# A new order for one step of a fused embedding, attention and linear kernel on one core

## The chip, the cores and the metric

One core of a Trainium2 chip runs the whole program. The metric is device time in microseconds (us). PE is TensorE, ACT is ScalarE, DVE is VectorE, POOL is GpSimd, and SP is the engine that issues most of the DMAs.

## The reference, cut to what matters

For 32 sequences of 512 tokens, and all in float32:

```python
x   = emb_table[ids] * sqrt(128) + positions          # 512 tokens x 128 channels
x   = x.T                                             # 128 x 512
xc  = conv(x, conv_w, taps=3, causal) + conv_b        # 128 x 512
y0  = [x;  spos0.T @ softmax(x,  over channels)]      # 256 x 512
y1  = [xc; spos1.T @ softmax(xc, over channels)]      # 256 x 512
h   = [y0; y1]                                        # 512 x 512
h   = h + attention(layernorm(h))                     # one head, width 512
h   = h + ternary_linear(layernorm(h))                # weights cut to -s, 0, s
```

## The kernel before

**Data.** One sequence is a tile of 512 rows in four blocks of 128: x, its extension, the convolution, its extension (`X_BLK`, `XEXT_BLK`, `CONV_BLK`, `CEXT_BLK`). Every large product is split in float16: each operand is a high part (`_hi`, written by ACT) and the rest (`_lo`, written by DVE or POOL), so that a product is three matmuls (`split_product`, L511), or two where the right side is the ternary matrix. A product of 128 rows is one "tile" of 12 matmuls (8 for the linear layer, `ffn`). Query and key weights are merged in the prologue, so a sequence needs four tiles each of `queries`, `scores`, `attend` and `values`, and four of `ffn`. The operands that must be turned are turned by DMA transposes on SP (`turn_p`, `turn_n`, `turn_n2`, `turn_sel`), a high and a low one for each tile.

**The step.** Each engine runs its own `step(b, p)`, written out by hand, 33 times with b from -1; in a step four sequences are at work: scores, exponentials, `attend` and second layer norm of b; `ffn` of b-1; `queries` and `values` of f = b+1; convolution, both extensions and first layer norm of g = b+2; embedding, its turn through DRAM (`spill_x`, `move_x`) and its channel softmax of e = b+3. The order inside a step is nothing but the order in which the calls stand; engines meet at semaphores. `p` picks one of two buffers for `h` and `res`.

**PE.** In `step` (L638): four score tiles, the convolution of g (9 matmuls), ffn tiles 0 and 1, the first extension (3 matmuls, L537 to L539) with four transposes (L546), ffn tiles 2 and 3, four query tiles, the second extension, four attend tiles, four value tiles. Convolution and both extensions write the same PSUM bank `fr[0]`, so the first extension waits for `h_conv_ready`, that is for ACT's copy of the convolution (`store_conv`, L748). Score, ffn, query, attend and value tiles go round five banks, and each waits for the reader of the tile that stood in its bank: exponentials (`prob_ready`), `add_ffn` (`y_ready`), `query_rest` (`q_split`), `add_attention` (`h1_ready`), `value_rest` (`v_split`).

**ACT.** `step` (L855) starts with `store_x` (L741, L744: x of g into `x_hi` and `h`), then for each score tile `score_exp` (L813) and `prob_half` (L820), with the channel softmax of e between; after the fourth come `store_conv`, `store_ext` (L754), the second channel softmax, `query_half` (L802), the first layer norm (`ln1_guess`, four `ln1_normalise` L778, `n_half` L785) and, tile by tile, the second one (`ln2_guess` L759 and L761, `ln2_normalise` L791, `n2_half` L798), last `value_half` (L807).

**DVE.** `step` (L1153): `x_rest` (L976, the low part of x of g), `embed` (L935), `channel_shift` (L954, L959), four `score_shift` (L1030, L1032, L1035) with `turn_x` (L942) and `channel_softmax` (L966, L968, L970) between, layer norm statistics of the blocks of `h` (L980), `add_ffn` (L1074), `query_row_term` (L1010), `query_rest` (L1016), `add_attention` (L1045) with `ln2_stats` (L1052, L1055) and `ln2_scale` (L1062 to L1068), `ln1_scale` (L993 to L1002) behind the first of them, `value_rest` (L1022).

**POOL.** `step` (L466): `add_ffn_bias` (L454, a wait before each of its four adds), `p_rest` (L429), `sel_rest` (L415), `gather` (L406), `add_attention_bias` (L446, four adds behind a single wait: all four stores of sequence b-1 must have landed, since `res` is reused), `n_rest` (L422), `n2_rest` (L436).

**SP.** `step` (L339): eight transposes of P, `spill_x`, stores 0 and 1 of sequence b-1, `turn_sel(g, 1)`, stores 2 and 3, `move_x`, `turn_sel(e, 0)`, then sixteen transposes for the two layer norms.

## Time and profile before

| | |
|---|---|
| median of 3 runs | 1820.08 us (1819.59 to 1820.11) |
| profiled execution, its own time | 1823.54 us |
| its span, first to last instruction | 1821.7 us |
| PE busy | 1722.1 us, 95% of the span |
| DVE busy | 1255.0 us, 69% |
| POOL busy | 993.3 us, 55% |
| ACT busy | 910.0 us, 50% |
| chain that ended last, by engine | PE 36%, ACT 21%, DVE 17%, issue 15% |

Busy time says how long an engine had work in it. The chain that ended last is followed back from the last instruction, at each step to what released it. A PE record ends by a model (0.38 us after its start for a matmul of 512 columns, while the next one starts 0.216 us after it), so that PE's lost time is best read from starts: a gap between two starts of more than 0.216 us.

### The profile page before, as it was taken

The page shows a single profiled execution, that of the slowest core. Times are in us where ns is not written, and L with a number is a line of the kernel's source. Part 1 is how long each engine was busy: PE and PEld are TensorE (multiplying, and loading weights), DVE is VectorE, ACT ScalarE, POOL GpSimd, SP SyncE. Part 2 cuts the span into 40 slices and gives each one's busy share as a digit, 9 for nine tenths or more (in the row PEclk, how much of TensorE's full clock was granted, in tenths as well). Part 3 has the DMA queues.
Part 4 walks back from the last instruction along what each step waited for, and adds up shares of the span by engine and source line. Part 5 has one row for each costly group of instructions (what it writes and reads, how often), then busy time and mean ns, then how long its engine had stood idle before and what let it go on. Part 6 is the DMA issues. An engine that isn't in the chain of part 4 may idle for free.

```text
span 1821.7 us, 28651 instructions
## 1 busy us (share of the span) xinstructions
PE 1722.1 (95%) x7898; PEld 783.9 (43%) x7898; DVE 1255.0 (69%) x2940; ACT 910.0 (50%) x1771; POOL 993.3 (55%) x874
## 2 busy tenths in 40 slices
PE   7798999999999999999999999999999999999996
PEld 3344444444444444444444444444444444444442
DVE  4777676777776777767677767677777677776653
ACT  2345555445555544554544555544555554555532
POOL 3345655556655556555556555555665555655532
PEclk8999999999999999999999999999999999999998
DMA  6235344444334445434444434444434444544333
GB/s 189 63 75 109 81 103 104 102 108 117 86 94 104 103 101 121 95 86 104 103 101 115 106 81 103 104 101 109 116 85 95 104 101 103 122 90 87 85 72 90
DMA packets 537060, 183.16 MB, mean 101 GB/s; under 512 B 494656, under 2 KB 511552, under 8 KB 537024
## 3 DMA queue, kind: packets, MB, share of 16 engines
q1 hardware_dynamic: 532928, 174.34, 40.8%
q0 software_dynamic: 4096, 8.40, 2.0%
q8 instruction: 16, 0.26, 0.1%
q14 instruction: 20, 0.16, 0.0%
HBM read 23.21 MB, written 41.94 MB: 36 GB/s over the span
## 4 chain that ended last, share of the span: by engine, by line
PE 36%; ACT 21%; DVE 17%; issue 15%; SPq 1%; ACTq 1%; DVEq 0%; DMA 0%
PE mm L515 9%; PE mm L513 9%; PE mm L514 9%; ACT w_sb L791 5%; ACT n L778 4%; PE mm L580 4%; PE mm L581 3%; DVE s_max L1030 3%; DVE xe L935 3%; ACT v_hi L807 2%; ACT n_hi L785 2%; ACT w_sb L813 2%; ACT rstd L759 2%; ACT n_hi L798 1%; DVE ch_sum L966 1%
## 5 line engine op out<-in xcount | busy, mean ns | idle before, releaser
L422 POOL TENSOR_TENSOR n_lo<-n,n_hi 128x512 f16<-128x512 f32 x128 | 145.7, 1161 | 237.5 <-ACT n_hi L785 237.5
L429 POOL TENSOR_TENSOR w_sb<-w_sb 128x512 f16<-128x512 f32 x128 | 151.3, 1182 | 165.0 <-ACT w_sb L820 165.0
L436 POOL TENSOR_TENSOR n_lo<-w_sb,n_hi 128x512 f16<-128x512 f32 x128 | 148.4, 1159 | 147.0 <-ACT n_hi L798 147.0
L580 PE MATMUL mm<-tern,n2t_hi 128*128 128x512 f16 x512 | 195.6, 382 | 14.1 <-DMA n2t_lo<-n_lo 14.1
L513 PE MATMUL mm<-vo_hi,nt_hi 128*128 128x512 f16 x512 | 194.8, 380 | 3.3 <-DVE q_lo L1016 3.3
L581 PE MATMUL mm<-tern,n2t_lo 128*128 128x512 f16 x512 | 195.6, 382 | 0.0
L813 ACT ACTIVATE w_sb<-mm,s_bias 128x512 f32<-128x512 f32 x128 | 87.4, 683 | 215.8 <-DVE s_bias L1035 215.8
L513 PE MATMUL mm<-v_hi,pt_hi 128*128 128x512 f16 x512 | 194.1, 379 | 0.9 <-DVE res L1074 0.9
L515 PE MATMUL mm<-vo_hi,nt_lo 128*128 128x512 f16 x512 | 194.8, 380 | 0.0
L514 PE MATMUL mm<-vo_lo,nt_hi 128*128 128x512 f16 x512 | 194.6, 380 | 0.0
L513 PE MATMUL mm<-nt_hi,m_hi 128*128 128x512 f16 x512 | 194.6, 380 | 0.0
L514 PE MATMUL mm<-nt_lo,m_hi 128*128 128x512 f16 x512 | 194.6, 380 | 0.0
L515 PE MATMUL mm<-nt_hi,m_lo 128*128 128x512 f16 x512 | 194.5, 380 | 0.0
L513 PE MATMUL mm<-nt_hi,q_hi 128*128 128x512 f16 x512 | 194.0, 379 | 0.0
L514 PE MATMUL mm<-nt_lo,q_hi 128*128 128x512 f16 x512 | 194.0, 379 | 0.0
L515 PE MATMUL mm<-nt_hi,q_lo 128*128 128x512 f16 x512 | 194.0, 379 | 0.0
L514 PE MATMUL mm<-v_lo,pt_hi 128*128 128x512 f16 x512 | 194.0, 379 | 0.0
L515 PE MATMUL mm<-v_hi,pt_lo 128*128 128x512 f16 x512 | 194.0, 379 | 0.0
L802 ACT ACTIVATE q_hi<-mm,q_bias 128x512 f16<-128x512 f32 x128 | 87.9, 687 | 207.3 <-PE mm L515 207.3
L1022 DVE TENSOR_TENSOR v_lo<-mm,v_hi 128x512 f16<-128x512 f32 x128 | 82.7, 686 | 123.1 <-ACT v_hi L807 123.1
L1016 DVE SCALAR_TENSOR_TENSOR q_lo<-mm,q_bias,q_hi 128x512 f16<-128x512 f32 x128 | 92.9, 747 | 100.9 <-ACT q_hi L802 100.9
L406 POOL DMA_INDIRECT gathered_sb<-in_emb,idx x128 | 123.3, 963 | 58.6 <-issue 32.6
(129 smaller groups left out, 3418.1 us busy)
## 6 DMA issues: line engine op xcount, KB each, us to landing
out_h<-res SPq DMA_DIRECT2D x64, 256.0 KB, 2.3
out_h<-w_sb SPq DMA_DIRECT2D x64, 256.0 KB, 2.3
x_turn<-x_blk SPq DMA_DIRECT2D x32, 256.0 KB, 2.6
x_t<-x_turn SPq DMA_DIRECT2D x128, 64.0 KB, 2.0
w_sb<-in_w_qkv SPq DMA_DIRECT2D x8, 256.0 KB, 4.6
gathered_sb<-in_emb,idx POOLq DMA_INDIRECT x128
nt_hi<-n_hi SPq DMA_TRANSPOSE x128, 2.3
nt_lo<-n_lo SPq DMA_TRANSPOSE x128, 2.3
```

The source lines that it names most:

```text
L406: nc.gpsimd.indirect_dma_start(out=gathered_sb[:, c, :], out_offset=None, in_=emb, in_offset=bass.IndirectOffsetOnAxis(ap=idx[:, c:c + 1], ...
L422: nc.gpsimd.tensor_tensor(out=n_lo[:, j, :], in0=n[:, j, :], in1=n_hi[:, j, :], op=ALU.subtract).then_inc(n_split, 1)
L429: nc.gpsimd.tensor_tensor(out=p_lo[:, j, :], in0=prob[:, j, :], in1=p_hi[:, j, :], op=ALU.subtract).then_inc(p_split, 1)
L436: nc.gpsimd.tensor_tensor(out=n2_lo[:, j, :], in0=n2[:, j, :], in1=n2_hi[:, j, :], op=ALU.subtract).then_inc(n2_split, 1)
L513: nc.tensor.matmul(dst[:, :], a_hi(c), b_hi(c), start=(c == 0), stop=False)
L514: nc.tensor.matmul(dst[:, :], a_hi(c), b_lo(c), start=False, stop=False)
L515: last = nc.tensor.matmul(dst[:, :], a_lo(c), b_hi(c), start=False, stop=(c == NT - 1))
L580: nc.tensor.matmul(dst[:, :], n2t_hi[:, c, half(j)], tern[:, c, :], start=(c == 0), stop=False)
L581: last = nc.tensor.matmul(dst[:, :], n2t_lo[:, c, half(j)], tern[:, c, :], start=False, stop=(c == NT - 1))
L791: nc.scalar.activation(n2[:, j, :], res[p][:, j, :], ACT.Identity, bias=rstd2[:, 4, j:j + 1], scale=rstd2[:, 3, j:j + 1]).then_inc(n2_read ...
L813: nc.scalar.activation(prob[:, j, :], mm[SCORE_BANK[j]][:, :], ACT.Exp, bias=s_bias[:, j:j + 1], scale=SCALE, accum_out=p_sum[:, j:j + 1]) ...
L1016: nc.vector.scalar_tensor_tensor(out=q_lo[:, j, :], in0=mm[QUERY_BANK[j]][:, :], scalar=q_bias[:, j:j + 1], in1=q_hi[:, j, :], op0=ALU.add ...
```

## The change

No instruction is added, removed or resized, and no buffer changes; what changes is the order of the calls within `step` on all five engines, and that x of a sequence is prepared a step earlier, with one such preparation (sequence 1) added to the prologue in exchange.

PE: the convolution opens the step, its extension and the transposes stand between the second and third score tile, the second extension stands before the last query tile.

```diff
                 f, g, o = b + 1, b + 2, 1 - p
-                if S:
-                    for j in range(NT):
-                        scores(b, p, j)
                 if TW:
                     convolution(g)
+                if S:
+                    scores(b, p, 0)
+                    scores(b, p, 1)
+                if TW:
+                    extension(g, 0)
+                    conv_transpose(g, p)
+                if S:
+                    scores(b, p, 2)
+                    scores(b, p, 3)
                 if G:
...
                     ffn(b - 1, 1)
-                if TW:
-                    extension(g, 0)
-                    conv_transpose(g, p)
-                if G:
                     pe.wait_ge(prob_ready, 4 * b + 2)
...
                     queries(f, o, 2)
+                if TW:
+                    extension(g, 1)
+                if QV:
                     if G:
...
                     queries(f, o, 3)
-                if TW:
-                    extension(g, 1)
                 if S:
```

ACT: `store_conv` opens the step, `store_ext` and the second channel softmax stand between the exponentials, `store_x` is called for e behind the third `ln2_guess`, and the first layer norm's guess stands before the last `query_half`.

```diff
             sel_half(1, 0)
+            store_x(1, 1)
             store_ext(0, 0, 1)
...
                 if TW:
-                    store_x(g, p)
+                    store_conv(g, p)
                 if S:
...
                     prob_half(b, 1)
-                if FR:
-                    sel_half(e, 0)
+                if TW:
+                    store_ext(g, p, 0)
+                    channel_exp(g, 1)
                 if S:
...
                     prob_half(b, 2)
-                    score_exp(b, 3)
-                    prob_half(b, 3)
                 if TW:
-                    store_conv(g, p)
-                    store_ext(g, p, 0)
-                    channel_exp(g, 1)
                     sel_half(g, 1)
+                if S:
+                    score_exp(b, 3)
+                    prob_half(b, 3)
+                if FR:
+                    sel_half(e, 0)
                 if QV:
-                    for j in range(NT):
-                        query_half(f, j)
+                    query_half(f, 0)
+                    query_half(f, 1)
+                    query_half(f, 2)
                 if TW:
...
                     ln1_guess(g)
+                if QV:
+                    query_half(f, 3)
+                if TW:
                     for j in range(NT):
                         ln1_normalise(g, p, j)
+                    n_half(g, 0)
+                    n_half(g, 1)
                 if S:
...
                 if TW:
-                    n_half(g, 0)
-                    n_half(g, 1)
+                    n_half(g, 2)
                 if S:
...
                 if TW:
-                    n_half(g, 2)
                     n_half(g, 3)
...
                     ln2_guess(b, 2)
+                if FR:
+                    store_x(e, 1 - p)
+                if S:
                     ln2_normalise(b, p, 2)
```

DVE: `x_rest` is called for e, before the last `add_attention`; the statistics of `h`, the channel softmax of g and the score shifts interleave anew; the four `add_ffn` come together; `ln1_scale` comes right behind the last statistics, ahead of the last `query_rest`.

```diff
             channel_softmax(1, 0)
+            x_rest(1)
             dve.wait_ge(h_ext_ready, 2)
...
                 f, g, e, o = b + 1, b + 2, b + 3, 1 - p
-                if TW:
-                    x_rest(g)
                 if FR:
                     embed(e)
-                    channel_shift(e, 0)
+                if TW:
+                    dve.wait_ge(h_conv_ready, g + 1)
+                    ln1_stats(p, X_BLK)
+                    ln1_stats(p, CONV_BLK)
                 if S:
...
                 if FR:
+                    channel_shift(e, 0)
                     turn_x(e)
...
                     score_shift(b, 1)
-                if FR:
-                    channel_softmax(e, 0)
-                if S:
-                    score_shift(b, 2)
-                if TW:
-                    ln1_stats(p, X_BLK)
-                if S:
-                    score_shift(b, 3)
-                if TW:
-                    dve.wait_ge(h_conv_ready, g + 1)
-                    ln1_stats(p, CONV_BLK)
-                if G:
-                    add_ffn(b - 1, o, 0)
-                    add_ffn(b - 1, o, 1)
                 if TW:
...
                     ln1_stats(p, XEXT_BLK)
-                if G:
-                    add_ffn(b - 1, o, 2)
+                if S:
+                    score_shift(b, 2)
                 if TW:
                     channel_softmax(g, 1)
+                if S:
+                    score_shift(b, 3)
+                if FR:
+                    channel_softmax(e, 0)
                 if G:
-                    add_ffn(b - 1, o, 3)
+                    for j in range(NT):
+                        add_ffn(b - 1, o, j)
                 if QV:
...
                         query_row_term(f, j)
-                    for j in range(NT):
+                    for j in range(NT - 1):
                         query_rest(f, j)
...
                     ln1_finish_stats(g)
+                    ln1_scale(g)
+                if QV:
+                    query_rest(f, NT - 1)
                 if S:
...
                     ln2_stats(b, p, 0)
-                if TW:
-                    ln1_scale(g)
-                if S:
                     add_attention(b, p, 1)
...
                     ln2_stats(b, p, 2)
+                if FR:
+                    x_rest(e)
+                if S:
                     add_attention(b, p, 3)
```

POOL and SP, in this order:

```diff
                     p_rest(b, 1)
-                if FR:
-                    sel_rest(e, 0)
-                if S:
                     p_rest(b, 2)
+                if TW:
+                    sel_rest(g, 1)
+                if S:
                     p_rest(b, 3)
+                if FR:
+                    sel_rest(e, 0)
                 if more:
                     gather(e + 1)
-                if TW:
-                    sel_rest(g, 1)
                 if QV:
...
                     n_rest(g, 1)
+                    n_rest(g, 2)
                 if S:
...
                 if TW:
-                    n_rest(g, 2)
                     n_rest(g, 3)
```

```diff
                     spill_x(e)
+                if TW:
+                    turn_sel(g, 1)
                 if G:
...
                     store(b - 1, 1 - p, 1)
-                if TW:
-                    turn_sel(g, 1)
+                if FR:
+                    move_x(e)
                 if G:
...
                 if FR:
-                    move_x(e)
                     turn_sel(e, 0)
...
                     turn_n(g, p, 1)
+                    turn_n(g, p, 2)
                 if S:
...
                 if TW:
-                    turn_n(g, p, 2)
                     turn_n(g, p, 3)
```

The rows below are the order in which each program holds its instructions, with the line numbers of its own version (those of the changed kernel are up to 14 higher). ISA and REGISTER_ALU rows are waits and their register work.

**SP, middle of a step.** Before, from behind the first two stores of b-1 (sel_t is the turned channel softmax, out_h a store, x_t the x transfers):

```order
L266 REGISTER_ALU
L269 ISA
L271 DMA_TRANSPOSE sel_t_hi<-sel_n_hi 128x4x128
L274 DMA_TRANSPOSE sel_t_lo<-sel_n_lo 128x4x128
L310 REGISTER_ALU
L311 ISA
L311 DMA out_h<-res 128x512
L310 REGISTER_ALU
L311 ISA
L311 DMA out_h<-res 128x512
L253 ISA
L262 DMA x_t<-x_turn 32x4x128 x4
```

The same place in the changed kernel:

```order
L275 DMA_TRANSPOSE sel_t_lo<-sel_n_lo 128x4x128
L311 ISA
L312 ISA
L312 DMA out_h<-res 128x512
L311 REGISTER_ALU
L312 ISA
L312 DMA out_h<-res 128x512
L254 ISA
L263 DMA x_t<-x_turn 32x4x128 x4
L311 REGISTER_ALU
L312 ISA
L312 DMA out_h<-res 128x512
```

The select transposes of g moved ahead of the first store, and the four x transfers from behind the last store to ahead of the third (the last row above); `turn_sel(e, 0)` follows the fourth.

**DVE, the end of the first layer norm's statistics.** Before:

```order
L986 BN_AGGR mv<-stats 128x2 x4
L1041 RECIPROCAL p_rcp<-p_sum 128x4
L1045 SCALAR_TENSOR_TENSOR w_sb<-mm,p_rcp,w_sb 128x512
L1052 BN_STATS stats<-w_sb 128x6
L1053 ISA
L1054 MEMSET spare 128x1
L1055 BN_AGGR mv<-stats 128x2
L991 REGISTER_ALU
L993 SCALAR_TENSOR_TENSOR rstd<-mv,rstd 128x4
L995 REGISTER_ALU
L996 SCALAR_TENSOR_TENSOR rstd<-rstd 128x4
```

The same place in the changed kernel:

```order
L1000 BN_AGGR mv<-stats 128x2 x4
L1005 REGISTER_ALU
L1007 SCALAR_TENSOR_TENSOR rstd<-mv,rstd 128x4
L1009 REGISTER_ALU
L1010 SCALAR_TENSOR_TENSOR rstd<-rstd 128x4
L1012 REGISTER_ALU
L1013 SCALAR_TENSOR_TENSOR rstd<-rstd 128x4
L1015 REGISTER_ALU
L1016 SCALAR_TENSOR_TENSOR rstd<-mv,rstd 128x4
L1030 SCALAR_TENSOR_TENSOR q_lo<-mm,q_bias,q_hi 128x512
L1055 RECIPROCAL p_rcp<-p_sum 128x4
L1059 SCALAR_TENSOR_TENSOR w_sb<-mm,p_rcp,w_sb 128x512
```

The four small operations of `ln1_scale` (L993 to L1002, now L1007 to L1016) moved ahead of the first `add_attention` and of the last `query_rest`.

**ACT, the end of a step and the start of the next.** Before:

```order
L791 ACTIVATE w_sb<-w_sb,rstd 128x512
L798 ACTIVATE n_hi<-w_sb 128x512
L807 ACTIVATE v_hi<-mm 128x512 x3
L738 ISA
L741 ACTIVATE x_hi<-x_t 128x512
L743 ISA
L744 ACTIVATE h<-x_t 128x512
L810 ISA
L812 REGISTER_ALU
L813 ACTIVATE w_sb,p_sum<-mm,s_bias 128x512
```

The same place in the changed kernel:

```order
L796 ACTIVATE w_sb<-w_sb,rstd 128x512
L803 ACTIVATE n_hi<-w_sb 128x512
L812 ACTIVATE v_hi<-mm 128x512 x3
L752 REGISTER_ALU
L753 ACTIVATE h<-fr,conv_b_sb 128x512
L815 ISA
L817 REGISTER_ALU
L818 ACTIVATE w_sb,p_sum<-mm,s_bias 128x512
```

The two activations of `store_x` left this place for the middle of the second layer norm, and the copy of the convolution took it.

## Rows read from the trace of the kernel before

**Rows 1.** The page, busy time: us (share of the span) xinstructions.

```profile
PE 1722.1 (95%) x7898; PEld 783.9 (43%) x7898; DVE 1255.0 (69%) x2940; ACT 910.0 (50%) x1771; POOL 993.3 (55%) x874
```

**Rows 2.** The waits: engine line <- releaser: us in total, times, longest.

```profile
PE fr L537 <- ACT h L748: 58.8, 30, 3.0
```

**Rows 3.** Timeline of PE, one step: start, us, engine line, names, idle before.

```profile
909.70 0.38 PE L513 MATMUL mm<-nt_hi,q_hi 128*128 128x512 f16 x1
...
925.25 0.38 PE L581 MATMUL mm<-tern,n2t_lo 128*128 128x512 f16 x1
...
927.55 0.38 PE L537 MATMUL fr<-sel_t_hi,spos_hi 128*128 128x512 f16 x1 [1.93 <-ACT h L748]
...
928.63 0.38 PE L580 MATMUL mm<-tern,n2t_hi 128*128 128x512 f16 x1
...
942.45 0.38 PE L537 MATMUL fr<-sel_t_hi,spos_hi 128*128 128x512 f16 x1
...
963.81 0.38 PE L513 MATMUL mm<-nt_hi,q_hi 128*128 128x512 f16 x1
```

**Rows 4.** Timeline of ACT in the same step.

```profile
911.91 0.64 ACT L744 ACTIVATE h<-x_t 128x512 f32<-128x512 f32 x1
...
926.20 0.63 ACT L820 ACTIVATE w_sb<-w_sb 128x512 f16<-128x512 f32 x1
926.74 0.67 ACT L748 ACTIVATE h<-fr,conv_b_sb 128x512 f32<-128x512 f32 x1
...
951.29 0.28 ACT L759 ACTIVATE rstd<-mv,ln_eps 128x1 f32<-128x1 f32 x1
```

**Rows 5.** Timeline of DVE in the same step.

```profile
910.57 1.89 DVE L1022 TENSOR_TENSOR v_lo<-mm,v_hi 128x512 f16<-128x512 f32 x3 [2.03 <-ACT v_hi L807]
...
914.23 1.75 DVE L935 SCALAR_TENSOR_TENSOR xe<-gathered_sb,pos_sb 128x512 f32<-128x512 f32 x1
...
920.94 0.69 DVE L966 TENSOR_REDUCE ch_sum<-chan 128x4 f32<-128x512 f32 x1 [0.49 <-ACT chan L728]
...
930.07 0.69 DVE L959 TENSOR_TENSOR chan<-fr,ch_max 128x512 f32<-128x512 f32 x1
930.68 0.68 DVE L980 BATCH_NORM_STATS2 stats<-h 128x6 f32<-128x512 f32 x1
...
932.85 0.69 DVE L970 SCALAR_TENSOR_TENSOR chan<-chan,ch_rcp 128x512 f32<-128x512 f32 x1
...
945.98 0.75 DVE L1045 SCALAR_TENSOR_TENSOR w_sb<-mm,p_rcp,w_sb 128x512 f32<-128x512 f32 x1 [0.79 <-PE mm L515]
```

**Rows 6.** Timeline of SP, issues of the same step.

```profile
929.86 1.20 SPq L296 DMA_TRANSPOSE pt_lo<-w_sb  x1
931.24 0.45 SPq L250 DMA_DIRECT2D x_turn<-x_blk  x1
...
935.97 1.19 SPq L274 DMA_TRANSPOSE sel_t_lo<-sel_n_lo  x1
937.40 0.97 SPq L311 DMA_DIRECT2D out_h<-res  x2
938.71 1.78 SPq L262 DMA_DIRECT2D x_t<-x_turn  x4
```

**Rows 7.** Timeline of POOL in the same step.

```profile
911.25 5.86 POOL L454 TENSOR_TENSOR res<-res,b_ffn_sb 128x512 f32<-128x512 f32 x4
...
940.22 4.95 POOL L446 TENSOR_TENSOR res<-h,attn_bias 128x512 f32<-128x512 f32 x4 [4.34 <-DMA out_h<-res]
```

**Rows 8.** DVE's L976: duration ns min/median/max, first and last start.

```profile
L976 DVE TENSOR_TENSOR x_lo<-x_t,x_hi x32: 685/1709/1722, 24.8 to 1669.9; 128x512 f16<-128x512 f32 x32
```

**Rows 9.** Timeline of DVE and POOL in step -1.

```profile
78.53 6.72 DVE L1010 CUSTOM_DVE_ANT_0 junk<-n,key_row,bqbk 128x512 f32<-128x512 f32 x1
...
79.76 4.93 POOL L446 TENSOR_TENSOR res<-h,attn_bias 128x512 f32<-128x512 f32 x4
```

**Rows 10.** Timeline of PE in step 1, its first wait.

```profile
163.24 0.39 PE L580 MATMUL mm<-tern,n2t_hi 128*128 128x512 f16 x1 [2.03 <-DMA n2t_lo<-n_lo]
```

More of the change, by code:

```diff
@@ L472, in step @@
                     p_rest(b, 1)
+                    p_rest(b, 2)
+                if TW:
+                    sel_rest(g, 1)
+                if S:
+                    p_rest(b, 3)
                 if FR:
                     sel_rest(e, 0)
-                if S:
-                    p_rest(b, 2)
-                    p_rest(b, 3)
                 if more:
                     gather(e + 1)
-                if TW:
-                    sel_rest(g, 1)
                 if QV:
@@ L871, in step @@
                     prob_half(b, 2)
+                if TW:
+                    sel_half(g, 1)
+                if S:
                     score_exp(b, 3)
                     prob_half(b, 3)
-                if TW:
-                    store_conv(g, p)
-                    store_ext(g, p, 0)
-                    channel_exp(g, 1)
-                    sel_half(g, 1)
+                if FR:
+                    sel_half(e, 0)
                 if QV:
-                    for j in range(NT):
-                        query_half(f, j)
+                    query_half(f, 0)
+                    query_half(f, 1)
+                    query_half(f, 2)
                 if TW:
@@ L1154, in step @@
                 f, g, e, o = b + 1, b + 2, b + 3, 1 - p
-                if TW:
-                    x_rest(g)
                 if FR:
                     embed(e)
-                    channel_shift(e, 0)
+                if TW:
+                    dve.wait_ge(h_conv_ready, g + 1)
+                    ln1_stats(p, X_BLK)
+                    ln1_stats(p, CONV_BLK)
                 if S:
@@ L1201, in step @@
                     ln2_stats(b, p, 0)
-                if TW:
-                    ln1_scale(g)
-                if S:
                     add_attention(b, p, 1)
```

## The prediction

> **What bounds the kernel now.** I read the page first, then the waits, then one step in the timeline of each engine. On the page PE is busy for 1722 of 1822 us [rows 1]: the other engines matter only where PE waits for them. In the waits a single one of PE's recurs, once a step: the first extension (L537) waits for ACT's copy of the convolution (L748), 58.8 us in 30 steps [rows 2]. The timeline of one step shows it from both sides. A step lasts 963.81 - 909.70 = 54.11 us. Its 64 matmuls from 928.63 to 942.45 start every 0.216 us. After the last ffn matmul at 925.25 the next start was due at 925.47 and comes at 927.55, so 2.08 us are lost, and PE without waits would need 54.11 - 2.08 = 52.03 us a step [rows 3]. The convolution itself had been done for more than four us; ACT reached its copy at 926.74 only because it stands behind the fourth `prob_half` [rows 4]. So the bound is a loop: PE's extension waits for ACT, ACT for DVE's score shifts, and DVE starts the step late, at 910.57 + 1.89 = 912.46, because its last `value_rest` waited for ACT [rows 5].
>
> **What the change removes.** I count from the start of a step's convolution as 0. It is done at 9 x 0.216 + 0.17 = 2.1, ACT copies it first thing (0.67, so by 2.8, or by about 4.2 if ACT is late), and PE asks for it after two score tiles, at 33 x 0.216 = 7.1. The wait goes. In the table of waits PE's idle time is taken from a modelled end, 0.16 us behind the next regular start, so the thirty waits are worth 58.8 + 30 x 0.16 = 63.6 us. The ffn's wait of 2.03 us in step 1 for transposes of the second layer norm [rows 10] goes too, since the ffn starts one us later in the step and those transposes earlier. Gross: 65.6 us.
>
> **What is late next.** With PE at 52.03 us a step, the question is how long the other loop is, the one that need not pass through PE. Let d be the end of the last `value_rest` after PE's step has begun (2.8 before, measured from the first score tile). I walk from d to the next d.
>
> - From d to the end of the fourth `prob_half`: before, 926.83 - 912.46 = 14.4 [rows 4, 5]. DVE loses `x_rest` (1.72) and the channel softmax of e with a wait of 0.5 (0.69 + 0.2 + 0.69 + 0.49); it gains the convolution's and the extension's statistics (0.68 each), a channel shift (2 x 0.69) and the other channel softmax (1.56), all from [rows 5]. That is 4.3 - 3.8 = +0.5, and some 0.4 for the extension's statistics, which now wait for a copy queued behind ACT's second exponential. 15.3.
> - From there SP issues the last pair of P transposes (2.8 with hand-over), the x spill (0.7), the pair of select transposes (2.8), stores 0 and 1 (1.3), now the four x transfers (2.0) and stores 2 and 3, the last one 0.65 later: 10.3. From its issue at 938.05 to POOL's start at 940.22 it is 2.2 [rows 6, 7]. Together 12.5. Before, the x transfers stood behind the stores; that is 2.0 us added here.
> - POOL's four adds: 4.95 [rows 7]. They end at d + 32.75, and `add_attention` needs them. Before, PE decided this point (the 0.79 behind L1045, rows 5, is a wait for PE); with PE unhindered its first attend tile is done at 34.1. So POOL decides as soon as d is over 1.35.
> - From `add_attention` 0 to the last `value_rest`: before, 966.57 - 945.98 = 20.6. ACT's first `ln2_guess` came 5.3 after `add_attention`, behind four normalisations [rows 4]; now those are over earlier and it comes when its statistics are there, after 1.7: -3.6. Two activations of x (0.64 each), `x_rest` and an `add_attention` behind it now stand in the chain: 1.2 + 0.69 + 0.7 less overlaps, +2.4. I take `x_rest` at 0.69, the fast one of its two durations [rows 8], since POOL has nothing to do when it is due (it waits for the next `n2_half`); the other end, 1.72, is for the range. 19.4.
>
> Sum: 15.3 + 12.5 + 4.95 + 19.4 = 52.15 us, against PE's 52.03. The two are equal within my errors. What keeps a small excess from hurting is slack. PE first feels a large d at the first query tile (needs the fourth exponential, at d + 14.6, against 20.3) and at the second extension (needs the select transposes, landed at d + 22.6, against 28.1): at d of 5.5. I work out that an unhindered PE leaves d at 1.5 at the start, so an excess of 0.12 us a step is absorbed over all the steps, and one of 0.3 for half of them.
>
> **The shared port** is what I trust least. In [rows 9] a DVE operation with two SBUF inputs takes 6.72 instead of 0.74 us: it starts just ahead of POOL's adds and ends half a us behind the last of them. In the step of [rows 5, 7], `embed` ends 0.55 behind one of POOL's L454 adds instead, which have a wait before each. The four adds of L446 have none between them. `ln1_scale` (two SBUF inputs, though only 4 columns) now comes at 31.4, 3.3 after the second extension, and POOL's adds run from d + 27.8 to d + 32.75: at d = 1.5 they cover it. Then the layer norms start 2.9 us later, and d grows by 2.8 in that step. But that very shift takes the adds to after 31.9 from d = 4.2 on, where `ln1_scale` is free again, and 4.2 is still below 5.5. So I expect a d of 4.2 to 5.5 after one or two steps, and little of it on PE. The Trainium skill, page "SBUF — State Buffer", section "SBUF: two separate sides", states that the pair is an exclusive lock, held for the whole instruction by whoever starts first. By that alone `ln1_scale` would wait for one add, at most 1.2 us, and the sum would not change; rows 9 show a wait across five POOL operations, so I go by the rows. For `embed` the lock may give something: POOL starts its L454 adds later now, and `embed` may end at d + 0.6 instead of d + 1.7, which makes the loop up to 0.8 shorter, 51.35.
>
> **Edits at nothing.** The second extension moved ahead of the last query tile: same matmuls, covered by slack of its transposes as above; if that cover goes, it waits at d over 5.5. SP has some 41 us of issues in 52 (28 transposes 1.31 apart and 4 us of the others, from rows 6), so its new order costs only where named. `n_rest` 2 ahead of `n2_rest` 0: these feed transposes that land near 59, needed at 65.4. In the prologue `store_x` and `x_rest` of sequence 1 are added (1.9 us), in exchange for the same work at the start of the first step.
>
> **The sum.** 65.6, less 4 for a loop 0.15 longer than PE over 28 steps, less 3 for steps -1 and 0, where POOL's adds wait for no store and the lock of rows 9 meets `ln1_scale` instead of `query_row_term`: 58.6, say 58. Against the profiled execution's own 1823.5 that gives 1765.5; the median of the runs shown is 3.5 below that execution, so the forecast is **1762 us**.
>
> **The rivals.**
>
> - *The loop decides, at about 53.2.* `x_rest` meets one of POOL's subtractions (+1.03), or ten hand-overs are each 0.1 longer than I took them. 1.15 x 28 = 32 less the 4 us of slack is 28 us given back instead of 4 to 7: 1788. For it: a chain of some forty operations summed. Against: POOL idle at that point. 0.22.
> - *The loop is below 52.* Everything in the list goes, and of step -1's other gaps some too: 1820 - 71 = 1749. 0.06.
> - *Slower: the lock of `ln1_scale` in every step.* If POOL's adds cover it in each step, the loop is 52.15 + 2.8 = 54.95, 0.85 over the step of now: 1820 + 0.85 x 28 = 1844. It decides from the point where the last store has landed before 31.9 in every step, that is if d settles below 4.2 although the loop is long. Against: at such a length PE waits for d, the second extension moves with it, and `ln1_scale` comes at d + 26, ahead of the adds. The same case holds any loop over 54.2 us. 0.08.
> - *No change:* the loop is 54.1 and the wait only moves, to the first query tile or the second extension. 0.04.
>
> The forecast's own case (loop 51.9 to 52.6, time 1750 to 1776) has 0.60. Above it the range goes into the first rival with 0.6 us of error on its loop: 1748 to 1796. About 0.2% (3.6 us) is what a measurement of this kernel can tell from no change. Faster 0.88, same 0.04, slower 0.08.
>
> **What would show it.** Steps 52.0 to 52.6 us apart; no wait of PE at the first extension, at most short ones at the first query tile or the second extension; the first LN1 scale operation either 0.16 us or, in a few steps only, ending just behind POOL's fourth bias add; `x_rest` at 0.69; POOL's four adds released by the store, and `add_attention` 0 waiting for POOL rather than PE. A step of 53 or more with PE waiting at the query tile says that the loop is longer than my sum; a step of 54 or more that it fails.

## The result and the profile after

The changed kernel takes **1767.68 us** (median of 4 runs, 1764.77 to 1770.05) against 1820.09 us of the kernel before on the same chip (4 runs, 1819.59 to 1822.57): ratio 0.971, 95% interval [0.969, 0.973]. That is faster, 6 us above the forecast of 1762 and inside its range. The profiled execution took 1770.05 us, its span 1768.3 us. Lines of code after the change stand up to 14 further down: both extensions are L539 to L541 (before L537 to L539), the convolution is L525 to L527, its copy L753, the four scale operations of the first layer norm (`ln1_scale`, LN1 for short) L1007 to L1016, `add_attention` L1059, `x_rest` L990, POOL's bias adds L448.

The page, busy times (answers to [rows 1]):

```profile
PE 1724.7 (98%) x7898; PEld 787.9 (45%) x7898; DVE 1237.2 (70%) x2940; ACT 913.2 (52%) x1771; POOL 981.3 (55%) x874
```

PE's busy time is what it was; its idle time fell from about 100 us to 44. The waits of PE (answers to [rows 2]; columns: engine, line, releaser, us in total, times, longest):

```profile
PE mm L582 <- DMA n2t_lo<-n_lo: 10.9, 1, 10.9
PE mm L515 <- DVE q_lo L1030: 6.5, 1, 6.5
PE fr L525 <- DVE x_lo L990: 6.3, 1, 6.3
...
PE fr L539 <- DMA sel_t_lo<-sel_n_lo: 2.0, 5, 0.7
PE fr L539 <- ACT h L753: 0.9, 1, 0.9
```

The row of 58.8 us in 30 waits is gone. What is left above 1 us occurs once or twice, at the start or the end of the program, except for the fourth row shown: short waits of the *second* extension for its select transposes. The head of a step shows why the first extension waits no more (timeline of PE and of ACT; answers to [rows 3, 4]):

```profile
363.16 0.38 PE L517 MATMUL mm<-vo_hi,nt_lo 128*128 128x512 f16 x1
363.37 0.38 PE L525 MATMUL fr<-x_hi,conv_w_hi 128*128 128x512 f16 x1
...
370.50 0.38 PE L539 MATMUL fr<-sel_t_hi,spos_hi 128*128 128x512 f16 x1
```

```profile
366.00 1.56 ACT L812 ACTIVATE v_hi<-mm 128x512 f16<-128x512 f32 x3
367.44 0.70 ACT L753 ACTIVATE h<-fr,conv_b_sb 128x512 f32<-128x512 f32 x1
```

The copy ends at 368.14, and the extension, 0.216 after the matmul ahead of it, comes at 370.50. Over the 28 steps that lie fully in the steady part (b from 1 to 28) the mean step is 52.14 us (52.02 in most, 52.2 to 52.9 in seven of them), where it was 54.22 (54.10, and 57.37 in the first of them).

Where the 53.4 us between the two spans come from, by PE's step starts: 28 x (54.22 - 52.14) = 58.2 us less in the steady steps, 1.7 us less in what follows the last of them, and **6.5 us more before step 1**: its first matmul starts at 155.28 us, where it was 148.74.

DVE shows where both the start and the odd long steps come from. The LN1 scale operations of one step, and POOL in the same stretch (timelines; answers to [rows 5, 7]):

```profile
342.78 0.52 DVE L1007 SCALAR_TENSOR_TENSOR rstd<-mv,rstd 128x4 f32<-128x4 f32 x1 [0.68 <-ACT rstd L766]
343.33 1.19 DVE L1010 SCALAR_TENSOR_TENSOR rstd<-rstd 128x4 f32<-128x4 f32 x1
344.56 1.19 DVE L1013 SCALAR_TENSOR_TENSOR rstd<-rstd 128x4 f32<-128x4 f32 x1
345.78 1.19 DVE L1016 SCALAR_TENSOR_TENSOR rstd<-mv,rstd 128x4 f32<-128x4 f32 x1
```

```profile
342.01 4.94 POOL L448 TENSOR_TENSOR w_sb<-h,attn_bias 128x512 f32<-128x512 f32 x4 [5.02 <-DMA out_h<-w_sb]
```

and the next step:

```profile
394.81 0.16 DVE L1007 SCALAR_TENSOR_TENSOR rstd<-mv,rstd 128x4 f32<-128x4 f32 x1 [0.68 <-ACT rstd L766]
...
397.58 0.75 DVE L1059 SCALAR_TENSOR_TENSOR w_sb<-mm,p_rcp,w_sb 128x512 f32<-128x512 f32 x1 [1.14 <-PE mm L517]
```

```profile
396.35 4.95 POOL L448 TENSOR_TENSOR res<-h,attn_bias 128x512 f32<-128x512 f32 x4 [4.90 <-DMA out_h<-res]
```

In the first of these steps POOL's adds cover the scale operations, in the second they come after them. The covered step has four operations of four columns that take 4.1 us in place of 0.7, each of the last three ending 1.22 behind the one ahead of it, that is with one of POOL's four adds of 4.94 / 4. The two kinds of step alternate: a free one ends with a small d (the end of the last `value_rest` behind the step's start, as in the prediction) of 2.4 to 3.2, the next is then covered and leaves a d of 4.6 to 5.8, the next is free. Only at the upper end of that, from about 5.1 on, does the second extension wait. The last pair also says something that I had wrong: `add_attention` 0 starts at 397.58, released by PE, while POOL's adds run from 396.35 to 401.30. It does not wait for them: in the code it waits for the adds of its own sequence, and these were made a step earlier.

### The profile page after: what moved, and what is told of

Read it like the earlier page. It is cut to its first block, busy times and chain, and to the rows that moved or that the text cites. A ratio compares the mean times of both kernels' runs of the same rounds, so it can differ in the third digit from the quotient of the medians.

```text
span 1768.3 us, 28691 instructions
## 1 busy us (share of the span) xinstructions
PE 1724.7 (98%) x7898; PEld 787.9 (45%) x7898; DVE 1237.2 (70%) x2940; ACT 913.2 (52%) x1771; POOL 981.3 (55%) x874
## 4 chain that ended last, share of the span: by engine, by line
PE 80%; DVE 7%; ACT 4%; issue 4%; DMA 2%; SPq 2%; POOL 0%; DVEq 0%; ACTq 0%; POOLq 0%
PE mm L515 21%; PE mm L516 21%; PE mm L517 21%; PE mm L582 5%; PE mm L583 5%; ACT w_sb L796 1%; DMA sel_t_lo<-sel_n_lo 1%; PE fr L525 1%; PE fr L526 1%; PE fr L527 1%; PE mm L598 1%; PE fr L539 1%; DVE stats L994 1%; DVE s_max L1044 1%; PE fr L540 1%
## 5 line engine op out<-in xcount | busy, mean ns | idle before, releaser
L438 POOL TENSOR_TENSOR n_lo<-w_sb,n_hi 128x512 f16<-128x512 f32 x128 | 148.4, 1159 | 247.1 <-ACT n_hi L803 246.8
L408 POOL DMA_INDIRECT gathered_sb<-in_emb,idx x128 | 132.5, 1035 | 59.1 <-issue 32.8
```

What stands on the lines that cost most here:

```text
L408: nc.gpsimd.indirect_dma_start(out=gathered_sb[:, c, :], out_offset=None, in_=emb, in_offset=bass.IndirectOffsetOnAxis(ap=idx[:, c:c + 1], ...
L438: nc.gpsimd.tensor_tensor(out=n2_lo[:, j, :], in0=n2[:, j, :], in1=n2_hi[:, j, :], op=ALU.subtract).then_inc(n2_split, 1)
```

## The experiments

All were compared with the kernel before on the same chip. Steps are the mean of the same 28.

**The changed kernel again**, as the base of comparison.

> The changed kernel once more, as the yardstick for the kernels beside it: ratio to the kernel before 0.971, steps of 52.02 us between steps that are 0.2 to 0.9 us longer, d (the end of the last value_rest after the step's convolution has begun) changing between about 2.6 and 5.2.

1768.78 us (1764.46 to 1771.05), ratio 0.969 [0.967, 0.971], steps 52.21, ten waits of the second extension with 5.0 us. The alternation is there again.

**The LN1 values in PSUM**, so that each of the four scale operations reads one operand from there.

```diff
-        mv1 = sb("mv1", [P, NT, 2])
+        mv1 = fr[2][:, 0:2 * NT].rearrange("p (j k) -> p j k", k=2)
+        half_up1 = fr[2][:, 2 * NT:3 * NT]
...
-                rs, half_up, root = rstd1[:, 1, :], rstd1[:, 2, :], rstd1[:, 3, :]
+                rs, half_up, root = rstd1[:, 1, :], half_up1, rstd1[:, 3, :]
```

> The mean, variance and one intermediate of the first layer norm live in PSUM, so none of the four operations of ln1_scale has two SBUF inputs. Theory A (what is left over PE's 52.02 us a step comes from the port lock: each of the four small operations waits for one of POOL's bias adds, which makes the tail of every second step 2.5 us later): all four operations take 0.16 us in every step, d is 2.6 in every step, PE has no wait at the second extension, every step lasts 52.02 us, and the time falls by 2 to 5 us (ratio 0.968 to 0.970). Theory B (the prediction's: a loop through stores, bias adds and add_attention of 52.15 us): d stays at 4.2 to 5.5 and the steps at 52.14 us on average; no change in time.

**1758.70 us** (1758.36 to 1759.45), ratio 0.964 [0.963, 0.965]: the fastest of all, and 10 us below the changed kernel where theory A expected 2 to 5, since it had left out the start. Every steady step is 52.02 us, d is 2.40 to 2.43 in each, PE has no wait in them. In step -1, where the first scale operation of the changed kernel takes 5.22 us, the four take 0.16 or 0.17 (timelines of DVE, the changed kernel first, then this one with its lines 3 further down):

```profile
85.92 5.22 DVE L1007 SCALAR_TENSOR_TENSOR rstd<-mv,rstd 128x4 f32<-128x4 f32 x1 [0.68 <-ACT rstd L766]
91.18 0.16 DVE L1010 SCALAR_TENSOR_TENSOR rstd<-rstd 128x4 f32<-128x4 f32 x1
```

```profile
85.82 0.17 DVE L1010 SCALAR_TENSOR_TENSOR fr<-fr,rstd 128x4 f32<-128x4 f32 x1 [0.64 <-ACT rstd L769]
86.02 0.17 DVE L1013 SCALAR_TENSOR_TENSOR fr<-fr,rstd 128x4 f32<-128x4 f32 x1
```

Step 1 then starts at 147.5 instead of 155.3. Of the 10.7 us between the two spans (1768.3 and 1757.6), 7.8 come from the start and 28 x 0.12 = 3.3 from the steps, and 0.5 is given back at the end. The 6.5 us lost before step 1 were two such waits: 5.1 in step -1 and, by the same trace, 1.6 in step 0 (an operation of 1.73 at 134.69).

**Some 2 us of DVE work more in that kernel**, three reductions behind `embed` whose results nothing uses.

> The kernel with the first layer norm's small values in PSUM, and three more reductions (0.6 us each, one SBUF input) behind embed in every step that has one; they change no output. Theory A: d is 2.6 and PE feels a late start of DVE only from about 5.05 on, so all 1.9 us are absorbed: the same time as without them within 2 us, and no PE wait over 0.3 us. If DVE, or a loop through it, decided the step (theory B with its slack used up), each step would be 1.0 to 1.9 us longer: 1795 to 1820.

1760.65 us (1758.67 to 1764.60), ratio 0.965 [0.963, 0.966]. All steady steps 52.02, no wait, d 2.40 as without them; the 2 us cost nothing but a longer start (step 1 starts at 153.25, where it was 147.45). With the scale operations free, DVE's loop has at least that much room.

**POOL's four adds as one instruction.**

```diff
-                for j in range(NT):
-                    nc.gpsimd.tensor_tensor(out=res[p][:, j, :], in0=h[p][:, j, :], in1=attn_bias[:, :],
-                                            op=ALU.add).then_inc(res_ready, 1)
+                nc.gpsimd.tensor_tensor(out=res[p][:, :, :], in0=h[p][:, :, :],
+                                        in1=attn_bias[:, :].unsqueeze(1).to_broadcast([P, NT, T]),
+                                        op=ALU.add).then_inc(res_ready, 4)
```

> The changed kernel with POOL's four bias adds as one instruction over all four tiles. Theory A (a DVE operation with two SBUF inputs waits for the one POOL instruction that is running, to its end): in the steps where the adds cover ln1_scale its first operation lasts until 0.02 us behind the end of the one long add (up to 4.9 us), and the other three take 0.16 us each; the sum is about the same, so the time is within 5 us of the changed kernel's 1768. Theory B (DVE gets a turn at intervals of about 1.2 us, whatever POOL's instruction): all four operations show about 1.2 us under the one add, as now.

1771.44 us (1768.97 to 1772.76), ratio 0.971 [0.969, 0.972], steps 52.38. One covered step, DVE and POOL (timelines):

```profile
395.13 3.85 DVE L1007 SCALAR_TENSOR_TENSOR rstd<-mv,rstd 128x4 f32<-128x4 f32 x1 [0.68 <-ACT rstd L766]
399.01 0.16 DVE L1010 SCALAR_TENSOR_TENSOR rstd<-rstd 128x4 f32<-128x4 f32 x1
399.21 0.16 DVE L1013 SCALAR_TENSOR_TENSOR rstd<-rstd 128x4 f32<-128x4 f32 x1
```

```profile
394.45 4.51 POOL L447 TENSOR_TENSOR res<-h,attn_bias 128x2048 f32<-128x2048 f32 x1 [5.12 <-DMA out_h<-res]
```

The add ends at 398.96, the first operation at 398.98, and the other three are free. Theory A holds: an operation waits to the end of the POOL instruction that is running, whatever its length. Over the covered steps the operation that waits takes 3.50 to 4.52; in two of them the first got through in 0.16 as the add began, and the second waited. The time is 2.7 us over the changed kernel's second measurement (the kernel before took 1824.1 beside either), within the 5 that were expected.

**`ln1_scale` at its old place**, behind the first `add_attention` and its statistics.

```diff
                 if TW:
                     ln1_finish_stats(g)
-                    ln1_scale(g)
...
                     ln2_stats(b, p, 0)
+                if TW:
+                    ln1_scale(g)
+                if S:
                     add_attention(b, p, 1)
```

> The changed kernel with one part undone: ln1_scale behind the first add_attention and its statistics again, 3 to 4 us later in the step. Theory A: it then lies in the window of POOL's bias adds (d + 28 to d + 33) in every step, also when PE is late, since the window and the operations move together. From the end of ln1_scale to the next d the trace of the changed kernel has 21.5 us, and the lock ties that end to d + 33, so steps of 54.0 to 54.6 us, PE waiting some 2 us a step at the second extension or the first query tile, time 1820 to 1840: the whole gain is gone. Theory B, and the view that the order of ln1_scale is a detail: 3.5 us later in a chain that has 2.5 us of slack to PE, so 1 us a step, 1790 to 1800.

1842.81 us (1840.59 to 1844.73), ratio 1.011 [1.009, 1.012], steps 54.91: **1.1% slower than the kernel before**. Of PE's gaps in the 28 steps 34.7 us are at the second extension, 24.0 at the first query tile, and 21.0 at the first extension, which waits for ACT's copy again: d is 6.5 to 8.8 in these steps, so that the copy is late too. Both the step and the time lie a little above what was expected. It is the size of the forecast's slower rival (54.95 a step), by another way: here the scale operations come later in the step, and meet the adds in every one of them.

**The same place with the operands in PSUM** tells the place from the wait.

> The changed kernel with ln1_scale behind the first add_attention and its statistics again (the place that gave mean steps of 54.91 us and 1842.8 us), but with two small operands of those operations in PSUM, so that none of them reads two SBUF tiles. Theory A (the waits for POOL are what made the late place dear): each of the four operations takes 0.16 us wherever it stands, and the place itself costs only what stands ahead of it, about 3 us from the end of the first add, of which d of 2.4 can take up most: steps 52.0 to 53.1 us, 1760 to 1792 us, ratio to the kernel before 0.967 to 0.984, at most short waits of PE at the second extension. Theory B (the late place is dear by itself, since layer norm, transposes and query tiles all start later): steps stay at 54.5 to 54.9 us and 1830 to 1843 us, although the four operations are at 0.16 us.

1796.84 us (1796.60 to 1797.58), ratio 0.985 [0.984, 0.987], steps 53.35. The four operations at 0.16 or 0.17 in the midst of the adds (34.1 to 39.0 of that step; timelines of DVE and POOL):

```profile
1040.42 0.17 DVE L1010 SCALAR_TENSOR_TENSOR fr<-fr,rstd 128x4 f32<-128x4 f32 x1
1040.63 0.17 DVE L1013 SCALAR_TENSOR_TENSOR fr<-fr,rstd 128x4 f32<-128x4 f32 x1
```

```profile
1037.33 4.96 POOL L450 TENSOR_TENSOR res<-h,attn_bias 128x512 f32<-128x512 f32 x4 [4.96 <-DMA out_h<-res]
```

Theory B falls, and theory A's bounds were 0.25 a step and 5 us too low. With the operands in PSUM at both places, the old place costs 53.35 - 52.02 = 1.33 us a step by itself; with them in SBUF the wait for POOL adds 54.91 - 53.35 = 1.56 there, and 0.12 at the new place. So the move of `ln1_scale` ahead of `add_attention`, which I had counted as a risk, is a needed part of the change in this order.

**Only ACT's copy moved**, in the kernel before: `store_conv` goes from behind the fourth `prob_half` to between the third and the fourth exponential.

```diff
                     prob_half(b, 2)
+                if TW:
+                    store_conv(g, p)
+                if S:
                     score_exp(b, 3)
                     prob_half(b, 3)
                 if TW:
-                    store_conv(g, p)
                     store_ext(g, p, 0)
```

> The kernel before with one move on ACT: the copy of the convolution between the third prob_half and the fourth score_exp. Theory A: the copy starts about 1.5 us earlier (its input is done at 922.2 in the step shown, ACT is free at 925.2), PE's wait at the first extension falls from 2.08 to 0.5 to 0.7 us, steps of 52.5 to 52.8 us, ratio 0.975 to 0.982. Rival (the wait only moves, to the first query tile, since the fourth exponential is 0.6 us later): steps of 53.5 us or more.

1775.16 us (1773.98 to 1776.55), ratio 0.974 [0.973, 0.976], steps 52.58. The wait shrinks to half a us a step, as theory A has it (waits of PE):

```profile
PE fr L537 <- ACT h L748: 12.7, 29, 1.5
```

One moved call takes 2.6% off, where the whole change takes 2.9 to 3.1% (its two comparisons).

**That, and the convolution between score tiles 1 and 2 on PE**, in the kernel before, with the copy behind the second `prob_half`.

> The kernel before with two moves only: the convolution between the second and third score tile on PE, and its copy (store_conv) behind the second prob_half on ACT. By the timeline of before the copy is then done some 13.2 us after the first score tile and the first extension is asked for at 15.8: theory A (the extension's wait for the copy was the only thing between before and PE's own 52.02 us a step) expects no wait there, steps of 52.02 to 52.2 us and a ratio of 0.967 to 0.972, as much as the whole change. Rival: without x prepared a step ahead the loop through DVE's head (x_rest 1.7 us) keeps the step at 53 us or more, ratio 0.98 or more.

1765.55 us (1759.94 to 1767.47), ratio 0.968 [0.967, 0.970], steps 52.08, which is the whole change's time within what can be told apart. The rival falls: here x is prepared at the head of its own step, and the step is no longer for it. One step of this kernel, that starts at 878.6 (timelines of POOL and DVE), and the same operation in the kernel before, 2.5 us behind the adds of [rows 7]:

```profile
908.20 4.93 POOL L446 TENSOR_TENSOR res<-h,attn_bias 128x512 f32<-128x512 f32 x4 [4.35 <-DMA out_h<-res]
```

```profile
914.52 0.16 DVE L997 SCALAR_TENSOR_TENSOR rstd<-mv,rstd 128x4 f32<-128x4 f32 x1
```

```profile
947.67 0.16 DVE L993 SCALAR_TENSOR_TENSOR rstd<-mv,rstd 128x4 f32<-128x4 f32 x1
```

Counted from the start of the step, POOL's adds run at 29.6 to 34.5 here and the scale operations come at 35.9, with 0.16 each in 26 of the 28 steps. In most steps of the kernel before it is 30.5 to 35.5 and 38.0. In the changed kernel the adds start at 30.0 to 33.9, near where they were, but the scale operations come at 31.4 to 32.2, some 6 us earlier: so the cover is of the change's own making.

**The x transfers behind stores 2 and 3 again**, in the changed kernel.

> The changed kernel with one part undone on SP: the four x transfers behind stores 2 and 3 again. POOL's bias adds then start and end some 3 us earlier, at about d + 25 to d + 30, so at d = 2.4 to 3 only the last one or two of them meet ln1_scale. Theory A (port lock): ln1_scale is delayed by at most 1.5 us instead of 3.4, the change between d of 2.6 and 5.2 goes, d stays under 4, PE has no waits at the second extension, steps 52.02 us, 3 to 6 us faster than the changed kernel. Theory B (loop through stores, adds and add_attention): the loop is 2 to 3 us shorter and PE decides, same time; but the add_attention 0 would have to start at the end of the adds.

1769.95 us (1768.10 to 1770.97), ratio 0.971 [0.969, 0.973]: no change, and my theory A missed. The last store is issued earlier, but POOL starts 3.2 to 4.2 us behind it, not the 2.2 of [rows 6, 7], so the adds start at d + 26 to 27 and still meet at least one scale operation in every steady step. In the changed kernel it is 2.5 to 3.9. What makes a store land later in this order, since it is not the x transfers ahead of it, stays open. One steady step differs from the others (DVE and POOL, timelines):

```profile
1385.73 3.70 DVE L1006 SCALAR_TENSOR_TENSOR rstd<-mv,rstd 128x4 f32<-128x4 f32 x1 [0.68 <-ACT rstd L765]
1389.47 0.16 DVE L1009 SCALAR_TENSOR_TENSOR rstd<-rstd 128x4 f32<-128x4 f32 x1
```

```profile
1384.49 4.92 POOL L447 TENSOR_TENSOR w_sb<-h,attn_bias 128x512 f32<-128x512 f32 x4
```

Here the stores had landed before POOL was ready, and it went into the adds without a wait. A single scale operation then waits for the last of them (1384.49 + 4.92 = 1389.41), though it came 1.24 us behind the start of the first.

**x prepared at the head of its own step again**, in the changed kernel (both halves, on ACT and on DVE; the later calls and those of the prologue go).

```diff
                 if TW:
+                    store_x(g, p)
                     store_conv(g, p)
...
+                if TW:
+                    x_rest(g)
                 if FR:
                     embed(e)
```

> The changed kernel with x prepared at the head of its own step again (store_x on ACT, x_rest on DVE). Theory A: the convolution, now first on PE, must wait for ACT's two activations and x_rest behind the last value_half, 2.7 to 3.7 us in every step, so steps of 54.7 to 55.7 us and a ratio of 1.01 to 1.03: x a step ahead is what allows the convolution to stand first. Rival (the place of x is a detail, as DVE and ACT have slack): PE waits under 1 us, ratio under 0.985.

1957.46 us (1953.59 to 1961.28), ratio 1.073 [1.071, 1.075], steps 58.47: the rival falls, and theory A was some 3 us a step too low. The convolution waits for `x_rest` in all steps, and then its own matmuls are slow (timeline of PE):

```profile
927.89 0.55 PE L525 MATMUL fr<-x_hi,conv_w_hi 128*128 128x512 f16 x1 [4.51 <-DVE x_lo L988]
928.23 0.63 PE L526 MATMUL fr<-x_lo,conv_w_hi 128*128 128x512 f16 x1
928.65 0.63 PE L527 MATMUL fr<-x_hi,conv_w_lo 128*128 128x512 f16 x1
...
931.52 0.38 PE L515 MATMUL mm<-nt_hi,q_hi 128*128 128x512 f16 x1
931.74 0.38 PE L516 MATMUL mm<-nt_lo,q_hi 128*128 128x512 f16 x1
```

```profile
927.90:931.20 3.30, 3.30 (x8) 0.51 0.48 95
931.60:936.00 4.40, 4.40 (x22) 1.00 0.12 23
```

(columns of the second: window; us; PE's busy time and count; granted clock; DMA share; GB/s.) Behind the wait they start every 0.43 us at a granted clock of 0.51, the lower of the two levels, 1.2 GHz, and after nine of them every 0.216 again at 1.00. The sum is 52.02 + 4.67 (mean wait) + 1.71 (mean loss to the clock, in all 28 steps) = 58.40. `x_rest` itself takes 1.69 in 27 of them, since it starts among POOL's adds of the ffn's bias.

**The same with the operands in PSUM.**

> The changed kernel with x prepared at the head of its own step (1957.5 us, mean step 58.47 us, PE waiting for x_rest up to 6.3 us a step), but with the same two operands in PSUM. Theory A (in that kernel the four LN1 scale operations lose 3.4 us a step to POOL's adds, and all of it comes back in the loop that runs over x_rest): steps about 58.5 - 3.4 = 55.1 us, between 54.4 and 55.6, 1845 to 1870 us, and the wait of PE at the convolution for x_rest shorter by about 3 us a step. Theory B (the wait at the convolution is set by what stands directly ahead of x_rest, the value tiles and x_rest's own 1.69 us, and by the lower clock after it): steps stay over 57 us and the time over 1910 us.

1885.89 us (1880.56 to 1888.76), ratio 1.033 [1.031, 1.036], steps 56.02. Sixteen of the 28 are at the full clock, and 14 of those take 55.26 or 55.27 us, near theory A's 55.1; the other twelve lose about 1.7 more to the lower clock behind the same wait; what decides between the two is not shown. The mean and the time lie between the two theories, since neither had counted the clock. So the scale operations' wait for POOL was worth 2.45 us a step in that order, 1.42 of it in PE's wait (4.67 to 3.25) and 0.96 in clock. What is left is the price of x at the head itself, 3.25 us of wait and 0.75 of clock; some 0.5 of the wait is POOL's again, as `x_rest` takes 1.23 and not 0.69.

## Why the prediction held, and where it did not

**The bound, and the wait that goes: right.** The first extension never waits in a steady step of the changed kernel, the copy ends at 4.8 behind the step's start where I had it at 2.8 to 4.2, and it is asked for at 7.1. Moving the copy alone takes away three quarters of the wait at L537 and brings 2.6%, so the 58.8 us row was the bound. The gross sum of 65.6 less the loop's 4 was 61.6; measured are 58.2 in the steps and 1.7 behind them, 59.9.

**PE's floor of 52.03 us: right.** The steps in which PE does not wait are 52.02, and with the LN1 values in PSUM all are.

**The other loop of 52.15 us: the step that failed.** The prediction said that POOL's adds end at d + 32.75 "and `add_attention` needs them", and that "POOL decides as soon as d is over 1.35". The adds of a step fill the residual tile of the *next* sequence; `add_attention` 0 needs the ones of the step before. The trace shows it starting at 397.58, released by PE, during the adds. The loop over SP, store, POOL and `add_attention` does not exist; that its sum of 52.15 meets the measured mean step of 52.14 is chance. What really runs from the adds to the next d is the wait of the scale operations: from the end of the last one to the next d it is 21.5 us (347 to 368.5), and where they are free PE decides, at d = 2.4 to 3.2. The floor of d is 2.4, as every step of the PSUM kernel has it, and not the 1.5 that the prediction took for the start. The kernel with 2 us more of DVE work shows the room that such a loop would not have had. The rival at 53.2 us a step hung on the same loop, so its 0.22 was worked out from something that isn't there; its time of 1788 is also some 3 us more than its own terms give (1820 - 65.6 + 28 + 3 = 1785).

**What is late next: right in place.** The only recurring wait left is at the second extension, from d of about 5.1 on rather than 5.5, 3.2 us in seven steps.

**The shared port: right that it would be met, wrong in its form.** I took a wait until the end of the last add, from [rows 9], and d settling at 4.2 to 5.5. Measured: each of the four operations waits for one add, 4.1 us in all when the first comes during the first add, and d does not settle but alternates. Rows 9 are of the other kind, without a wait of POOL ahead of its adds; in the steady steps, where POOL has waited for the stores, each operation is let in behind one add. The experiment with the single add shows the unit: it is one POOL instruction. This is what the Trainium skill says on its page "SBUF — State Buffer", section "SBUF: two separate sides": whoever starts first has the port pair for the whole instruction, and a DVE operation takes part in it with two SBUF inputs. The steady steps agree with it; the waits across several adds in steps -1 and 0 go beyond it, and there the measurement decides. The prediction set this rule aside at one add, 1.2 us, for the scale operations; it had overlooked that there are four of them, so by the rule too it is 4 x 1.2 less what had passed of the first. The size that I used, 2.9 us, was near by luck. `embed` at d + 0.6 was right. `x_rest` takes 0.69 in 17 of the 28 steps; in the other eleven, all of them steps with free scale operations and so late adds, it meets one of POOL's subtractions (`n2_rest`, L438) and takes 0.74 to 1.45, which the prediction had only in its first rival.

**The start: right in cause, half in size.** I took 3 us for steps -1 and 0; it is 6.5. In step -1 one scale operation does wait for all four adds (85.92 + 5.22 = 91.14; the adds are 86.20 to 91.12). With the operands in PSUM the whole loss goes.

**The balance.** Against the profiled execution I had 58, and it is 53.4: 1.7 less from the steps and their end and 3.5 more lost at the start make the 5.2 between the sum of 58.6 and the 53.4. The median of the changed kernel is 2.4 below its profiled execution, where I took 3.5 for it.

## What to carry to other kernels

A wait of PE that recurs once a step may hang on the place of one call in another engine's order; move that call alone first, as it brought 2.6% of 2.9 here, and with a second move, the convolution on PE, the whole gain (1765.55 us), while `ln1_scale` and x stayed where they were. Before a chain through several engines is summed, look up for each link which step's buffer it fills: one wrong link made a loop that agreed with the measurement by chance. When a change shifts POOL's work in time, list the DVE operations with two SBUF inputs that now lie under it, the tiny ones too, and give them a PSUM operand or a place that is clear of it.

## What was not expected of the hardware

- Four DVE operations on 4 columns each, of 0.16 us when POOL is not at work, take 1.19 us each under POOL's adds, and end 0.02 us behind the end of an add; those on 512 columns end 0.55 behind one. With one operand in PSUM they take 0.17 under the same adds. That the wait is for an instruction and not a slice of time is shown by up to 4.52 us under a single add of 4.51.
- Two kinds of wait for a series of four adds stand side by side. In the traces of this case with four adds and the operands in SBUF, 370 waits of a scale operation ended with the one add that was running, and in all of these POOL had waited for the stores ahead of its first add. In ten others POOL went into the adds without a wait (steps -1 and 0, and the one steady step shown above), and each of these ten lasted until the end of the fourth add, whether the operation came before the first (5.22 us), as the second began (3.70) or in the third (1.73). Why the two kinds differ was not tried.
- A wait of PE of about 3.45 us between two starts at the head of a step was followed by the lower clock in 12 of 28 steps of one kernel, one of 4.9 us (mean; 4.5 to 5.6) in 28 of 28 of another; the changed kernel has no such wait, and its convolutions run at 0.216 us a matmul throughout the steady steps.
